# A macaron transformer block on one core: the attention output moves into four shared PSUM banks, with new orders on every engine

## The edit

The bank O is dropped and a fourth shared bank D3 takes its place. Both `pv` products of a pair now use shared banks (D1 for the first sequence, D2 for the second), and `norm` reads the bank that the table names. `norm` also waits for the count of its own earlier products. The orders of TensorE, VectorE, ScalarE and GpSimd and the bank table are replaced. Among the differences: the second of the query and key products (`qk`, 1) and the last score unit (`main`, 1, 1) come one step later, the last `up` of the second feed-forward layer and the value product one step earlier, and the first feed-forward layer's gate and up products alternate.

```diff
 PE_ORDER = (
-    (2, "max", 0, 0), (5, "up", "ffn2", 2), (1, "down", "ffn1"), (2, "v"), (4, "lnT", "gelu"), (2, "max", 0, 1),
-    (3, "pv", 0), (2, "max", 1, 0), (5, "down", "ffn2"), (4, "w1", 0), (4, "w1", 1), (4, "w1", 2), (4, "w1", 3),
-    (1, "lnT", "attn"), (2, "max", 1, 1), (4, "w2"), (2, "nmT", 0), (1, "qk", 0), (0, "lnT", "ffn1"), (2, "main", 0, 0),
-    (3, "pv", 1), (2, "nmT", 1), (1, "qk", 1), (2, "main", 0, 1), (3, "wo"), (4, "lnT", "ffn2"), (0, "gate", "ffn1", 0),
-    (0, "gate", "ffn1", 1), (2, "main", 1, 0), (0, "up", "ffn1", 0), (0, "gate", "ffn1", 2), (4, "gate", "ffn2", 0),
-    (0, "up", "ffn1", 1), (2, "main", 1, 1), (4, "gate", "ffn2", 1), (4, "up", "ffn2", 0), (0, "up", "ffn1", 2),
-    (4, "up", "ffn2", 1), (4, "gate", "ffn2", 2),
+    (2, "qk", 1), (3, "main", 1, 1), (1, "down", "ffn1"), (4, "lnT", "gelu"), (5, "down", "ffn2"), (2, "max", 0, 0),
+    (3, "pv", 0), (2, "max", 0, 1), (4, "w1", 0), (4, "w1", 1), (4, "w1", 2), (4, "w1", 3), (1, "lnT", "attn"),
+    (2, "max", 1, 0), (4, "w2"), (2, "nmT", 0), (0, "lnT", "ffn1"), (2, "main", 0, 0), (1, "qk", 0), (0, "gate", "ffn1", 0),
+    (0, "up", "ffn1", 0), (0, "gate", "ffn1", 1), (2, "max", 1, 1), (3, "pv", 1), (2, "main", 0, 1), (0, "up", "ffn1", 1),
+    (4, "lnT", "ffn2"), (3, "wo"), (0, "gate", "ffn1", 2), (2, "nmT", 1), (4, "gate", "ffn2", 0), (1, "v"),
+    (2, "main", 1, 0), (4, "up", "ffn2", 0), (0, "up", "ffn1", 2), (4, "gate", "ffn2", 1), (4, "up", "ffn2", 1),
+    (4, "gate", "ffn2", 2), (4, "up", "ffn2", 2),
 )
 VE_ORDER = (
...
-    (5, "sg", "ffn2", 2), (2, "mx", 0, 0), (1, "res", "ffn1"), (1, "stat", "attn"), (2, "mx", 0, 1), (5, "mul", "ffn2", 2),
-    (3, "norm", 0), (2, "mx", 1, 0),
+    (2, "rot", 1), (5, "mul", "ffn2", 2), (0, "stat", "ffn1"), (1, "res", "ffn1"), (1, "stat", "attn"), (2, "mx", 0, 0),
+    (5, "res", "ffn2"), (2, "mx", 0, 1), (3, "norm", 0), (2, "mx", 1, 0), (4, "x2"), (0, "lo", "ffn1"), (4, "stat", "ffn2"),
+    (1, "rot", 0), (0, "sg", "ffn1", 0), (0, "mul", "ffn1", 0), (2, "mx", 1, 1), (0, "sg", "ffn1", 1), (3, "norm", 1),
 )
...
 BANK = {
-    ("max", 0, 1): "X", ("pv", 0): "O", ("max", 1, 0): "X", ("down", "ffn2"): "D1", ("w1", 0): "D2", ("w1", 1): "D0",
-    ("w1", 2): "D1", ("w1", 3): "D2", ("lnT", "attn"): "D0", ("max", 1, 1): "X", ("w2",): "D2", ("nmT", 0): "D0",
+    ("max", 0, 0): "X", ("pv", 0): "D1", ("max", 0, 1): "X", ("w1", 0): "D3", ("w1", 1): "D0", ("w1", 2): "D2",
+    ("w1", 3): "D3", ("lnT", "attn"): "D0", ("max", 1, 0): "X", ("w2",): "D2", ("nmT", 0): "D0", ("lnT", "ffn1"): "D1",
...
-        X, O, D0 = "X", "O", ("D0", "D1", "D2")
+        D0 = ("D0", "D1", "D2", "D3")
         bx = bank("bx", G)
         bxv = bx[:].rearrange("p (g c) -> p g c", g=G)
-        bo = bank("bo")
         bd = {d: bank(d) for d in D0}
...
                 elif name == "pv":
                     pe.wait_ge(vblk_done.sem, vblk_done.of(i))
                     pe.wait_ge(exp_done.sem, exp_done.of(i, 2 * w + 2))
+                    bo = bd[BANK[name, w]]
...
                 elif name == "norm":
+                    bo = bd[BANK["pv", w]]
+                    ve.wait_ge(ot_done.sem, ot_done.of(i, w))
                     ve.wait_ge(pv_done.sem, pv_done.of(i, w + 1))
```

More of the change, by code:

```diff
@@ L83 @@
+    (2, "max", 1, 0), (4, "w2"), (2, "nmT", 0), (0, "lnT", "ffn1"), (2, "main", 0, 0), (1, "qk", 0), (0, "gate", "ffn1", 0),
[4 rows of a table added]
 )
 VE_ORDER = (
[6 rows of a table removed]
+    (1, "mul", "ffn1", 1), (5, "lo", "ffn2"), (4, "u2"), (4, "stat", "gelu"), (5, "sg", "ffn2", 0), (1, "sg", "ffn1", 2),
+    (5, "mul", "ffn2", 0), (1, "mul", "ffn1", 2), (5, "sg", "ffn2", 1), (5, "mul", "ffn2", 1), (5, "sg", "ffn2", 2),
+    (2, "rot", 1), (5, "mul", "ffn2", 2), (0, "stat", "ffn1"), (1, "res", "ffn1"), (1, "stat", "attn"), (2, "mx", 0, 0),
@@ L91 @@
+    (5, "res", "ffn2"), (2, "mx", 0, 1), (3, "norm", 0), (2, "mx", 1, 0), (4, "x2"), (0, "lo", "ffn1"), (4, "stat", "ffn2"),
+    (1, "rot", 0), (0, "sg", "ffn1", 0), (0, "mul", "ffn1", 0), (2, "mx", 1, 1), (0, "sg", "ffn1", 1), (3, "norm", 1),
 )
 SC_ORDER = (
-    (4, "gelu", 3), (1, "lnh", "attn"), (0, "lnx", "ffn1"), (2, "blkk", 1), (2, "nmx", 0), (0, "lnh", "ffn1"),
-    (2, "exp", 0, 0), (4, "lnx", "ffn2"), (2, "nmx", 1), (2, "exp", 0, 1), (4, "lnh", "ffn2"), (0, "tanh", "ffn1", 0),
-    (0, "tanh", "ffn1", 1), (2, "exp", 1, 0), (1, "blkq", 0), (4, "tanh", "ffn2", 0), (0, "tanh", "ffn1", 2),
@@ L96 @@
-    (4, "tanh", "ffn2", 1), (2, "exp", 1, 1), (3, "lnx", "gelu"), (4, "tanh", "ffn2", 2), (2, "u"), (1, "blkk", 0),
-    (1, "blkq", 1), (3, "lnh", "gelu"), (1, "vx"), (0, "lnx", "attn"), (3, "gelu", 0), (3, "gelu", 1), (3, "gelu", 2),
+    (3, "exp", 0, 1), (3, "nmx", 1), (1, "tanh", "ffn1", 2), (5, "tanh", "ffn2", 0), (2, "vx"), (3, "exp", 1, 0),
+    (5, "tanh", "ffn2", 1), (5, "tanh", "ffn2", 2), (4, "lnx", "gelu"), (2, "blkq", 0), (3, "exp", 1, 1),
+    (4, "lnh", "gelu"), (2, "blkq", 1), (2, "blkk", 0), (1, "lnx", "attn"), (4, "gelu", 0), (4, "gelu", 1), (4, "gelu", 2),
@@ L98 @@
+    (4, "gelu", 3), (0, "lnx", "ffn1"), (1, "lnh", "attn"), (2, "nmx", 0), (0, "lnh", "ffn1"), (2, "exp", 0, 0),
+    (0, "tanh", "ffn1", 0), (0, "tanh", "ffn1", 1), (2, "u"), (4, "lnx", "ffn2"), (2, "blkk", 1), (4, "lnh", "ffn2"),
 )
 POOL_ORDER = (
-    (5, "rs", "ffn2"), (0, "rs", "ffn1"), (3, "xb"), (3, "acc", 0, 0), (2, "add", 0), (4, "ux"), (2, "add", 1),
-    (4, "rs", "gelu"), (3, "acc", 0, 1), (3, "acc", 1, 0), (1, "rs", "attn"), (4, "lo", "gelu"), (3, "acc", 1, 1),
-    (2, "nm", 0), (1, "lo", "attn"), (2, "us"), (2, "nm", 1),
+    (0, "rs", "ffn1"), (1, "rs", "attn"), (4, "lo", "gelu"), (3, "acc", 1, 0), (1, "us"), (4, "ux"), (2, "nm", 0),
@@ L103 @@
+    (1, "lo", "attn"), (3, "acc", 1, 1), (4, "rs", "ffn2"), (2, "xb"), (1, "add", 0), (2, "nm", 1), (2, "acc", 0, 0),
+    (3, "rs", "gelu"), (2, "acc", 0, 1), (1, "add", 1),
 )
 SP_ORDER = (
-    (0, "load"), (6, "store"), (3, "vdma"),
+    (0, "load"), (6, "store"), (2, "vdma"),
 )
 BANK = {
[8 rows of a table removed]
[8 rows of a table added]
 }
```

## The program it belongs to

```
x = x + 0.5 * ffn(layernorm(x))            # silu(gate) * up, then down; 128 -> 384 -> 128, int weights / 127
h = layernorm(x)
h = h + ls1 * wo(attention(norm1(h)))      # 16 heads of 8, rotary, causal window of 125 tokens
h = h + ls2 * (w2(gelu(w1(norm2(h)) + b1)) + b2)   # 128 -> 512 -> 128
x = x + h
x = x + 0.5 * ffn(layernorm(x))            # the same weights as the first
```

## The kernel as it stood

| what | value |
|---|---|
| median of 3 runs | 793.9 us |
| profiled execution, its own time | 793.78 us |
| its span in the trace | 791.7 us |
| TensorE matmul busy | 715.8 us (90%) |
| VectorE, ScalarE, GpSimd busy | 546.2, 547.1, 571.9 us |
| TensorE busy from 400 to 448.5 us | 47.90 of 48.5 us |
| TensorE busy from 600 to 700 us | 95.97 of 100 us |
| TensorE busy from 740 to 791.7 us | 32.92 of 51.7 us |
| TensorE share of the chain that ended last | 78% |

### One profiled run, no edit

One profiled execution on the slowest core, in us unless ns is written; L12 is line 12 of the kernel. 1 busy time (PEld: TensorE's weight loads), 2 busy tenths in 40 slices (PEclk: granted clock), 3 DMA queues, 4 the chain that ended last, 5 costly groups with the idle time before them and its releaser, 6 DMA issues.

```text
span 791.7 us, 26721 instructions
## 1 busy us (share of the span) xinstructions
PE 715.8 (90%) x10848; PEld 582.8 (74%) x10848; DVE 546.2 (69%) x1282; ACT 547.1 (69%) x974; POOL 571.9 (72%) x841
## 2 busy tenths in 40 slices
PE   2488799999999999999999999999999999898775
PEld 1366677888888878788878788788878888676553
DVE  5375766876877777777868777778868676665432
ACT  2246748878878687778788686878688785857332
POOL 4137889987878796978878796968778787968310
PEclk9888989999999999999999999999999999999897
DMA  4000101001010101010010101010010101010000
GB/s 145 14 17 13 27 5 25 6 18 27 15 29 10 34 3 35 10 31 13 16 29 16 29 2 39 7 32 12 15 29 2 29 1 29 3 27 4 14 14 13
DMA packets 55609, 16.66 MB, mean 21 GB/s; under 512 B 37696, under 2 KB 54976, under 8 KB 55488
## 3 DMA queue, kind: packets, MB, share of 16 engines
q1 hardware_dynamic: 55488, 14.95, 8.1%
HBM read 6.54 MB, written 4.19 MB: 14 GB/s over the span
## 4 chain that ended last, share of the span: by engine, by line
PE 78%; ACT 9%; DVE 7%; issue 3%; POOL 2%; DMA 0%; ACTq 0%; DVEq 0%; SPq 0%; POOLq 0%
PE D L576 11%; PE D L507 9%; PE bx L632 8%; PE bx L604 8%; PE D L669 8%; PE bo L644 6%; PE D L509 6%; PE D L508 6%; PE D L562 4%; PE bx L543 3%; ACT L496 2%; PE bx L627 2%; ACT pT L479 2%; PE D L658 2%; ACT act L496 2%
## 5 line engine op out<-in xcount | busy, mean ns | idle before, releaser
L781 DVE TENSOR_REDUCE nm<-bx 128x8 f32<-128x512 f32 (+4 forms) x160 | 146.2, 964 | 66.4 <-PE bx L549 59.6
L391 POOL TENSOR_TENSOR psum<-psum,pT 128x368 f32<-128x368 f32 (+1 forms) x192 | 162.4, 846 | 7.5
L479 ACT ACTIVATE pT<-bx 128x1872 f32<-128x1872 f32 x64 | 111.9, 1748 | 22.3 <-PE bx L549 13.3
L733 DVE SCALAR_TENSOR_TENSOR th<-th,D 128x512 f32<-128x512 f32 x96 | 64.6, 685 | 48.1 <-ACT th L462 47.8
L576 PE MATMUL D<-wdown,act 128*128 128x128 f32 x768 | 92.9, 277 | 4.4 <-DVE act L740 4.3
L576 PEld LDWEIGHTS D<-wdown,act 128*128 128x128 f32 x768 | 89.1, 192 | 9.6 <-DVE th L733 3.4
L393 POOL TENSOR_TENSOR psum<-pT 128x128 f32<-128x128 f32 (+2 forms) x160 | 88.1, 568 | 0.0
L462 ACT ACTIVATE th<-D 128x512 f32<-128x512 f32 x96 | 55.5, 592 | 40.1 <-PE D L509 35.3
L604 PE MATMUL bx<-kT,qblk 32*128 32x156 f32 (+3 forms) x2048 | 77.8, 289 | 4.8 <-DVE nm L781 4.8
L740 DVE TENSOR_TENSOR act<-th,D 128x512 f32<-128x512 f32 x96 | 64.5, 683 | 21.4 <-PE D L509 21.2
L604 PEld LDWEIGHTS bx<-kT,qblk 32*128 32x128 f32 x2048 | 69.0, 187 | 11.0 <-DVE nm L781 5.6
(11 more groups left out here) (134 smaller groups left out, 1700.8 us busy)
## 6 DMA issues: line engine op xcount, KB each, us to landing
x_in<-in_x SPq DMA_DIRECT2D x16, 256.0 KB, 2.8
vblk<-vn SPq DMA_DIRECT2D x256, 16.0 KB, 1.8
out_y<-x SPq DMA_DIRECT2D x16, 256.0 KB, 2.3
w<-in_w SPq DMA_DIRECT2D x2, 256.0 KB, 5.2
bconst<-in_bconst SPq DMA_DIRECT2D x1, 414.0 KB, 4.6
fconst<-in_fconst SPq DMA_DIRECT2D x1, 276.0 KB, 4.1
gate_i<-in_w_gate SPq DMA_DIRECT2D x1, 192.0 KB, 2.5
up_i<-in_w_up SPq DMA_DIRECT2D x1, 192.0 KB, 2.5
```

Source lines behind the costliest of these rows:

```text
L391: pool.tensor_tensor(to, to, p[0], ALU.add).then_inc(acc_done.sem, 1)
L479: sc.activation(pT[w][:, :, at:at + wide], bxv[:, :, 0:wide], ACT.Exp, scale=HD ** -0.5).then_inc(exp_done.sem, 1)
L733: ve.scalar_tensor_tensor(t, t, 1.0, bd[BANK["gate", w, c]][:], ALU.add, ALU.mult).then_inc(sg_done[w].sem, 1)
L781: ins = ve.tensor_reduce(nm[w][:, run[0]:run[-1] + 1].rearrange("p b g -> p g b"), bxv[:, :, at:at + wide * len(run)].rearrange("p g (b c) ...
```

## On the chip

New time over old: 1.0139, so slower.

The changed kernel takes 804.2 us (median of 4 runs, 803.69 to 805.82) against 793.58 us for the kernel before beside it: ratio 1.0139, 95% interval 1.0121 to 1.0157. It is about 10.6 us slower. The profiled execution took 804.0 us, its span is 802.0 us (before: 791.7).

A forecast was written before the change was run, and what follows sets the result against it. TensorE was taken to bound the kernel. From 793.9 us: -3 (waits relieved), -1.5 (fewer changes between row-tiled and full products), +5 (second maximum unit's waits), +1 (maximum's transpose) gave about 795 us, range 785 to 805 us.

The forecast's parts named there:

- TensorE bounds the kernel: Steady part: TensorE is nearly full, busy 47.90 of 48.5 us, so the change can give back only its few waits.
- the list of 9.6 us of waits: TensorE's waits from 140 to 700 us before the change; 6.3 us are the fourth GELU-layer product's, repeated 12 times.
- the way to a faster kernel: Four banks and spread-out gates remove remaining waits, ends overlap better: about 786 us; faster by over 0.2% had 0.38.
- the second maximum unit would wait for the reduction of the first: Score bank: 2.28 us product between units against 2.48 us reduction; 0.3 to 0.4 us in 16 pairs, about 5 us.
- the transposed maxima come back late to the scores: Only one other transpose, about 0.6 us, stands between the maximum's transpose and its scores; 1 to 2 us allowed.
- 3 us of other waits would be relieved: Steady waits other than the fourth GELU-layer product's: at most about 3 us can go, entered as -3.
- just as tight: Apart from the waits it named, the orders were taken as tight as before, so the sign was called uncertain.
- a fourth shared bank cannot remove the wait of the fourth GELU-layer product: First and fourth GELU-layer products share a bank before (D2) and after (D3), so the 6.3 us wait stays.
- fewer changes of shape: TensorE's order: fewer changes between row-tiled and full products, entered as -1.5 us.

## Review

### Why the prediction was right on the side and short on the size

**The main cause.** The change is slower because of its orders and bank table, which put four waits of 1.9 us together into every step of TensorE; under the orders of before, to have the attention output share a bank costs nothing. With the sharing alone, the orders of before and a table in which the four GELU-layer products had four banks, the kernel took 774.6 us against 793.88 us, and TensorE had no wait in its steady part: the step was 42.70 us. Before the change the step was 44.06 us, after it 44.81 us. Over 12 steps 0.75 us is 9.0 of the 10.3 us that the profiled span grew; the start gave back 1.9 us and the end cost 3.2 us more.

**How much of the forecast was luck.** It gave 0.42 to slower and 0.38 to faster, and its 795 us was 1.1 us above the time before, the small difference of added and saved time. The 804.2 us lie 0.8 us inside its upper bound of 805 us. So the side is owed to one wait that was read rightly, and the range held by little: the size came from waits that the sum did not have.

**That TensorE bounds the kernel, so that only waits count: right; that these were few: wrong.** The matmuls and the granted clock (1.00) are the same, and the gaps rose from 0.64 to 2.02 us a step. But the list of 9.6 us of waits, from which the prediction worked, was not all that could be given back: with the orders of before and the sharing alone the step was 1.36 us shorter, 16.3 us over 12 steps. So the way to a faster kernel that the prediction put at about 786 us, by four banks, was open and reached 774.6 us, but not with the new orders. The busy total misleads too: it fell from 715.8 to 705.2 us while the kernel became slower. A matmul of 512 columns is recorded with 0.39 us, and the next one starts 0.23 us after it (443.49 and 443.72 us in the changed kernel's trace), so a delay of up to 0.16 us between them is counted as busy. The Trainium skill (Perfetto Trace Analysis, "Identifying the Most-Contended Engine") says that matmul busy time is not a good measure of how near a kernel is to its limit, because pipelined instructions look smaller in the trace. The trace agrees that it is no good measure: 90% of the span before, 88% in the slower kernel. Of the two measures that the Trainium skill offers instead, the busy share of the weight loads would not have shown the loss either: 74% of the span in both.

**That the second maximum unit would wait for the reduction of the first, 0.3 to 0.4 us a step: right.** It waited 0.41 us, 4.9 us from 140 to 700 us. This is a comparison of two rows: the 2.28 us product that was left in between against the 2.48 us reduction. (What had stood there before was an up, a down and a value product and a transpose; the prediction calls two of them normalisation products, which changes nothing in the comparison.) The kernel before bears it out from the other side: there the same product stood alone behind a reduction of 2.11 us, and the list has no wait that recurs there. But it was priced as if every such wait could be bought back. With the first unit moved ahead of a down product the wait went, the step fell by only 0.28 us, and the end of the run lost what the steps had gained: 805.25 us.

**That the transposed maxima come back late to the scores, 1 to 2 us in all: the right order of size.** The transpose part that stands in between takes 0.73 us from its start to the next part's (408.12 to 408.85), and 0.53 us in the kernel with the sharing alone (442.88 to 443.41): 0.2 us a step, some 2.4 us over 12 steps. The wait list does not name it; that it is the maxima is read from ScalarE's copy of them, which ends at 408.75 us. No run moved it.

**That 3 us of other waits would be relieved: the step that failed.** The prediction took them off by the list of waits and assumed the rest of the orders to be "just as tight" as before. They were not: from 140 to 700 us the waits rose from 9.6 to 25.7 us. Two waits that it did not price cost about 0.5 and 0.23 us a step (5.6 and 2.5 us over eleven steps). The larger comes of VectorE's list: two gate operations, the first of which waits itself for ScalarE's table load, exp and tanh, stand ahead of the last maximum reduction, and another gate operation and the division behind it. The smaller is the last maximum unit's wait for that same exp, to read out the score area. When an up product was put ahead of the waiting score unit, the kernel took 805.37 us and the output projection waited instead. When the division was shortened, it took 804.45 us. With both it took 798.53 us, and the step fell by 0.43 us. So TensorE meets the same chain twice, and relief at one meeting place is taken back at the other.

**That a fourth shared bank cannot remove the wait of the fourth GELU-layer product: right for this table, wrong of the bank.** The first and the fourth product keep a common bank in the change (D3), and the wait grew to 0.73 us a step. In the trace the bank that could have relieved it, D1, is held by the first sequence's attention output: its reciprocal runs from 445.29 us, its division ends at 447.57 us, and the waiting product starts at 446.23 us. In the kernel with the sharing alone the attention output stood earlier against these products, its division ended at 431.92 us, 3.6 us before the fourth product started, the four products had four banks, and the wait was gone. The Trainium skill (Perfetto Trace Analysis, "Matmuls") says that independent matmul groups should rotate through different banks, so that the reading out of one overlaps the next. That run agrees: the fourth product started 0.23 us behind the matmul before it (435.30 to 435.53), where it had started 0.91 us behind it (442.04 to 442.95). The change's trace shows a fourth bank that did not help, held by a reader of 2.28 us (445.29 to 447.57) when it was wanted.

**The size.** The prediction's 795 us summed -3 (waits relieved), -1.5 (fewer changes of shape), +5 and +1. No run shows what fewer changes of shape were worth: the orders have 12 of them a step where there were 14. The fall of the busy time is no sign of them, because in the kernel with the sharing alone, which has all 14, it fell more: by 0.85 us a step, against 0.64 us in the change. The terms that were mis-sized are the relieved waits (3 us were taken off, and the list grew by 16.1 us) and the added ones: the four waits of the step sum to 1.9 us against 0.6 before, 1.3 us or some 16 us over 12 steps, where +6 had been set. The step grew by less, 0.75 us, because the shorter delays that the list does not name and that the old orders had with three banks are partly gone; this part is read from the step and the lists, not tested.

**What stays open.** The runs tie 0.43 us of the step, and 5.7 us of the total, to the chain between the first score unit and the projection. Of the 0.41 us behind the first reduction, moving the unit gave 0.28 us of the step, which the end took back. The rest of the 2.1 us above the step without waits is read from the trace alone: above all the GELU-layer wait (0.73) and the exp that the last maximum unit waits for (0.23). The new orders with a bank of its own for the attention output, or with another bank table, were not tried, so the orders and their table are not told apart, and a cost that sharing has in the new orders alone is not excluded.

### What to carry to other kernels

When an order is made anew, compare, for each buffer that is used again, the work left between its two uses with the time of its reader, and count what stands ahead of that reader in its engine's own list; one such pair of rows gave 0.3 to 0.4 us a step where 0.41 was measured, and the pair that was not worked out cost 0.5. Before crediting a repair with a wait's length, follow the reader's chain to the next place where the bound engine meets it: each of two edits that relieved one meeting place gave nothing, and both together gave 5.7 us. Test a change that joins a resource and a schedule by making the resource part alone: here, with a bank table made for the old orders, it was worth 19 us, and the schedule hid it.

### What the runs showed of the hardware

- TensorE can run this mixture with no recorded wait for 11 steps: 468.26 of 469.70 us busy at a granted clock of 1.00. A kernel that showed 98.5% busy (477.65 of 484.70 us) still had 3% of its step to give (1.36 of 44.06 us): the list of waits names 0.52 us of it a step, and delays of 0.1 to 0.3 us between matmuls are not in the list.
- A full product directly behind a row-tiled part starts slowly: in the changed kernel's trace the first three GELU-layer matmuls, behind such a part, take 0.81 us from their start to the start of the next three (443.15 to 443.96), and those take 0.69 us (443.96 to 444.65). It is not a price of the change of shape alone: behind the wait of 0.74 us, with no change of shape, the last three take 0.81 us as well (446.23 to 447.04).
- ScalarE's return from GELU to exp costs a table load of 1.28 us in each step, and in the changed kernel it lies at the head of the chain that TensorE waits for. The way to GELU costs the same (444.20 to 445.48 us): ScalarE idles for 2.67 us before it and loads only when the first GELU-layer product is done, and the fourth product waits for the GELU behind it.
